# Edge attributes in 1 MB chunks with two buffers, zero fills moved from ScalarE's queue to SyncE's

## The chip, the core and the metric

One NeuronCore of one Trainium2 chip runs the whole program. The metric is the device time of one execution in microseconds (us), first instruction to last. The engines are PE (TensorE), DVE (VectorE), ACT (ScalarE), POOL (GpSimd) and SP (SyncE, which only issues transfers). Transfers run on 16 DMA engines. In the profile, q1 is the queue that SP fills, q10 the one that ACT fills, q0 the one of POOL's indirect transfers. MB is a million bytes in what follows, except for the name "1 MB load", which is 1,048,576 bytes.

## What is computed

A graph network of two layers, 50,000 nodes of 128 features and 25,000 edges, sorted by target. The first layer takes the mean of the edge attributes at each target node, puts it beside the node's features and runs a two-layer MLP:

```
sums   = segment_sum(edge_attr, dst, num_segments=N)
counts = segment_sum(ones, dst, num_segments=N)
agg    = sums / maximum(counts, 1.0)[:, None]
h      = relu(concatenate([x, agg], -1) @ W1 + b1)
x      = layernorm(x + h @ W2 + b2)
```

The second layer is an attention over the same edges, followed by a second layer norm. It is not touched by the change.

## The kernel before

The program has three stages that follow one another, and every engine runs its own list of instructions.

**Edge stage.** The edges lie in 49 groups of 512 (`GROUP`). The attributes stand transposed in DRAM as `attrT[group, feature, edge]`. SP loads one group at a time (256 KB, L255) into one of the four slots of `attr_sb`, each with its own semaphore `attr_in[k]`; the load of group g waits until the scan of group g - 4 is over (`a_scan`, L253). DVE runs one scan per group (L661), which multiplies the running sum by a mask from PSUM and adds the attribute, so that it restarts at each new target. PE transposes the result back (L941), ACT scales it by one over the count and writes it into `rows` (L500), and POOL scatters the rows to `table_scratch` in DRAM by indirect transfers, four per group (L383). Rows of edges that are not the last of their target are skipped by an index out of bounds.

**Zero fills.** Nodes without edges need zeros in `table_scratch`. ACT issues 25 fills from the zeroed tile `mx`: four at the start (`ZFIRST`), then one behind every fourth group (`ZPACE = 4`, L508), and the rest behind its last group (L511). Twenty-four of them write 1,048,576 bytes each (L484). The last one, the tail (L487), writes the remaining 848 rows of 512 bytes from 16 partitions. Scatters and node loads wait for three regions of fills (`zero_out`).

**Node stage.** 98 groups of 512 nodes. SP loads `xn` (the features, L276) and `an` (the means from `table_scratch`, L332), PE transposes both (L960), ACT and DVE split them in high and low parts (`x_hi` at L518 is the first instruction of a group on ACT), PE runs the MLP, and SP stores the result. Four slots each. The first four `xn` loads are issued within the edge stage, at groups 20 to 23, and the `an` loads follow the last attribute load in SP's list. ACT's list holds the whole edge stage, then the remaining fills, then the node stage.

**Attention stage.** Gathers, attention, scatters of the output; it starts when the node stage is over.

In the set-up, SP also writes the biases to DRAM (`bias_d`, L261), loads the weights (L270), writes the reset mask (L287) and waits for `bias_out` before it reads the biases back (L289).

Of the kernel before, what the change touches and what calls it, by code (L numbers as in the profile page):

```python
# [12 lines left out]
P = 128  # L13
NODES = 50000
EDGES = 25000
# [19 lines left out]
ZFIRST = 4  # L35
ZPACE = 4
ZTAIL = 16
# [11 lines left out]
def build(nc, x, attrT, dst_tile, next_tile, src_tile, dst_row, prev_row, first_dst, last_dst, w1, b1, w2, b2, qkv_wT, qkv_b, out_wT,  # L49
# [7 lines left out]
    with ctx:  # L57
        def sb(name, shape, dt=F32):
            return ctx.enter_context(nc.sbuf_tensor(name, shape, dt))

        def sem(name):
            return ctx.enter_context(nc.semaphore(name))
# [47 lines left out]
        xn = sb("xn", [P, 4, TILES, P])  # L110
        an = sb("an", [P, 4, TILES, P])
        xT = sb("xT", [P, 2, GROUP])
        aT = sb("aT", [P, 2, GROUP])
# [64 lines left out]
        s = {n: sem(n) for n in names}  # L178
        attr_in = [sem(f"attr_in{k}") for k in range(4)]
        zero_out = [sem(f"zero_out{k}") for k in range(len(ZREGIONS) - 1)]  # L180
        dst_in = [sem(f"dst_in{k}") for k in range(4)]
# [53 lines left out]
        def stand(eng, gate):  # L235

            eng.sem_inc(s[gate], 1)
# [9 lines left out]
        def _(sp):  # L247
# [30 lines left out]
            def edge_load(g, k, _=None):  # L278
                if not isinstance(g, int) or 4 <= g < EG:
                    attr_load(g, k)  # L280
                if isinstance(g, int) and 20 <= g < 24:
                    x_load(g - 20, k)

            for g in range(4, 8):
                edge_load(g, g % 4)
            sp.wait_ge(s["setup_v"], RESET_MADE)
            sp.dma_start(reset_d.rearrange("(p c) -> p c", p=ER), reset_bf).then_inc(s["masks_out"], 16)  # L287
            sp.wait_ge(s["bias_out"], 16)
            sp.dma_start(bias3[:, :, :], bias_d.rearrange("(k b) f -> k b f", b=2)).then_inc(s["bias_in"], 16)  # L289
            for g in range(8, 24):  # L290
                edge_load(g, g % 4)
            steps(sp, EG, 0, edge_load, begin=24)
            sp.wait_ge(s["masks_out"], 16)

# [23 lines left out]
            def mean_load(g, k):  # L318
# [152 lines left out]
        def _(act):  # L471
# [5 lines left out]
            act.dma_start(bias_row[:, 1, :], out_b).then_inc(s["bias_row_in"], 16)  # L477
            act.wait_ge(s["zeros_set"], 1)

            def zero_fill(z):  # L480
                region = sum(z >= first for first in ZREGIONS[1:])
                base = z * ZSTEP
                if base + ZSTEP <= NODES:
                    act.dma_start(table_d[base:base + ZSTEP, :].rearrange("(p r) f -> p (r f)", p=P), zeros)\  # L484
                        .then_inc(zero_out[region], 16)
                else:
                    act.dma_start(table_d[base:NODES, :].rearrange("(p r) f -> p r f", p=ZTAIL),  # L487
                                  zeros[0:ZTAIL, 0:P].unsqueeze(1).to_broadcast((ZTAIL, (NODES - base) // ZTAIL, P)))\
                        .then_inc(zero_out[region], 16)

            for z in range(ZFIRST):
                zero_fill(z)
            act.wait_ge(s["setup_v"], RCOUNT_MADE)
# [145 lines left out]
        def _(dve):  # L639
# [14 lines left out]

            def sums(g, k, _=None):
                dve.wait_ge(s["a_same"], g + 1)
                dve.wait_ge(attr_in[k], slot_count(g, k, 16))
# [3 lines left out]
                V.tensor_tensor_scan(sumT[:, k, :], banks[MASK_BANKS[k]][:, :], attr_sb[:, k, :], start,  # L661
                                     ALU.mult, ALU.add).then_inc(s["a_scan"], 1)
# [46 lines left out]

            steps(dve, EG, 0, sums, begin=4)  # L710

# [373 lines left out]
```

## Time and profile before

| | us |
|---|---|
| median of 3 runs | 1303.86 (1301.3 to 1305.42) |
| the profiled execution | 1305.95 |
| its span, first to last recorded instruction | 1304.1 |
| PE / DVE / ACT / POOL busy in the span | 1062.2 / 1053.8 / 913.9 / 826.3 |
| zero fills issued, median time from issue to landing | 24 x 1024 KB, 7.4 |
| attribute loads issued, median time from issue to landing | 49 x 256 KB, 4.7 |

All times on the trace are counted from the start of the span. The span is 1.85 us shorter than the execution's own time, which is 2.09 us above the median. A busy share over the whole span says little here, because the three stages have different limits. The stages can be told apart in the 40 slices of the page: the edge stage takes the first three, the node stage reaches slice 22, the attention the rest.

### The profile page before, as it was taken

The numbers are of one execution on the slowest core, as the hardware profiler recorded it, in microseconds if no ns is written. First come the engines' busy times: TensorE is split into PE (matmuls) and PEld (weight loads), VectorE is DVE, ScalarE is ACT, GpSimd is POOL, SyncE is SP. The second block draws the span as 40 slices with busy tenths as digits, with TensorE's granted clock in tenths as the row PEclk, the third lists the DMA queues.
The fourth block names the chain that finished last, engine by engine and source line by source line (L and its number), as shares of the span: only waits on it lengthen the run. The fifth ranks groups of instructions, "written<-read, shape, count | busy, mean of one in ns | idle before, by whom it ended". The sixth has DMA issues, their size and how long they took to land. (4 is left out here: it accounts for less than half of the span.)

```text
span 1304.1 us, 25654 instructions
## 1 busy us (share of the span) xinstructions
PE 1062.2 (81%) x5742; PEld 777.4 (60%) x5742; DVE 1053.8 (81%) x3543; ACT 913.9 (70%) x2104; POOL 826.3 (63%) x797
## 2 busy tenths in 40 slices
PE   4675899999999999999996478888677777777762
PEld 3444678888888888888885244555444444444441
DVE  6672588898898989898989198999878888888872
ACT  3663588989898989898988356666565665655582
POOL 2777777777777732112122754777777777777776
PEclk8776899999999999999999698998998998989975
DMA  8999576677777766565654311111121112121111
GB/s 304 334 344 377 144 228 218 214 222 222 234 223 232 221 212 195 185 194 191 187 192 156 87 46 34 45 46 47 50 54 50 53 52 57 50 55 55 54 41 35
DMA packets 116651, 193.67 MB, mean 149 GB/s; under 512 B 35708, under 2 KB 45506, under 8 KB 113508
## 3 DMA queue, kind: packets, MB, share of 16 engines
q1 hardware_dynamic: 86568, 123.38, 30.3%
q0 software_dynamic: 25088, 43.70, 11.6%
q10 hardware_dynamic: 4924, 25.92, 5.4%
q14 instruction: 59, 0.48, 0.1%
q8 instruction: 12, 0.20, 0.1%
HBM read 97.72 MB, written 102.72 MB: 154 GB/s over the span
## 5 line engine op out<-in xcount | busy, mean ns | idle before, releaser
L390 POOL DMA_INDIRECT rows<-table_scratch,gather_i x196 | 197.2, 1006 | 244.3 <-SPq L358 186.3
L383 POOL DMA_INDIRECT out<-an,out_idx x196 | 221.1, 1128 | 65.3 <-issue 62.2
L390 POOL DMA_INDIRECT attr_sb<-table_scratch,src_idx x196 | 209.9, 1071 | 77.7 <-issue 74.0
L383 POOL DMA_INDIRECT table_scratch<-rows,scatter_i x196 | 194.6, 993 | 75.3 <-issue 55.8
L985 PE MATMUL bank<-w_sb,hT 128*128 128x128 f32 x1568 | 201.1, 281 | 0.0
L985 PEld LDWEIGHTS bank<-w_sb,hT 128*128 128x128 f32 x1568 | 182.4, 191 | 22.2 <-issue 22.2
L534 ACT ACTIVATE o<-o,nb,rs 128x128 f32<-128x128 f32 x392 | 160.8, 487 | 0.0
L585 ACT ACTIVATE xT<-bank 128x512 f32<-128x512 f32 x49 | 29.3, 597 | 165.5 <-PE bank L1007 165.5
L549 ACT ACTIVATE hT<-bank,b_sb 128x512 f32<-128x512 f32 x196 | 122.3, 676 | 5.8 <-PE bank L974 5.8
L541 ACT ACTIVATE x<-x,nb,rs 128x128 f32<-128x128 f32 x294 | 123.1, 487 | 2.6 <-DVE nb L736 2.6
L518 ACT ACTIVATE x_hi<-bank 128x512 fp32r<-128x512 f32 x98 | 58.6, 598 | 85.1 <-PE bank L960 74.9
L1004 PE MATMUL bank<-ident,attr_sb 128*128 128x128 f32 x196 | 34.1, 301 | 81.7 <-DMA attr_sb<-table_scratch,src_idx 81.7
L1004 PEld LDWEIGHTS bank<-ident,attr_sb 128*128 128x128 f32 x196 | 23.6, 149 | 117.6 <-DMA attr_sb<-table_scratch,src_idx 89.5
L974 PE MATMUL bank<-x_hi,w_hi 128*128 128x512 f32 x196 | 85.6, 437 | 0.0
L751 DVE BATCH_NORM_STATS2 st<-x 128x6 f32<-128x128 f32 x392 | 84.6, 278 | 0.0
L733 DVE TENSOR_TENSOR x_lo<-bank,x_hi 128x512 fp32r<-128x512 f32 x98 | 67.6, 690 | 19.5 <-ACT x_hi L518 19.4
L770 DVE BATCH_NORM_STATS2 st<-o 128x6 f32<-128x128 f32 x392 | 82.1, 271 | 0.3
L661 DVE TENSOR_TENSOR_SCAN sumT<-bank,sumT,attr_sb 128x512 f32<-128x512 f32 x48 | 61.6, 1283 | 24.1 <-DMA attr_sb<-attrT 14.6
L577 ACT ACTIVATE an<-xn,nb,rs 128x128 f32<-128x128 f32 x196 | 80.2, 489 | 0.4 <-DVE nb L835 0.4
L856 DVE TENSOR_TENSOR xn<-bank,rows 128x512 f32<-128x512 f32 x49 | 33.9, 691 | 55.3 <-PE bank L1034 54.9
L974 PE MATMUL bank<-a_hi,w_hi 128*128 128x512 f32 x196 | 77.5, 396 | 0.0
L974 PE MATMUL bank<-x_hi,w_lo 128*128 128x512 f32 x196 | 77.2, 394 | 0.0
(139 smaller groups left out, 2798.2 us busy)
## 6 DMA issues: line engine op xcount, KB each, us to landing
xn<-x SPq DMA_DIRECT2D x98, 256.0 KB
an<-table_scratch SPq DMA_DIRECT2D x98, 256.0 KB
table_scratch<-x SPq DMA_DIRECT2D x98, 256.0 KB
out<-o SPq DMA_DIRECT2D x98, 256.0 KB
table_scratch<-mx ACTq DMA_DIRECT2D x24, 1024.0 KB, 7.4
attr_sb<-attrT SPq DMA_DIRECT2D x49, 256.0 KB, 4.7
reset_sb<-reset_scratch SPq DMA_DIRECT2D x49, 128.0 KB
table_scratch<-rows,scatter_i POOLq DMA_INDIRECT x196
```

What stands on the lines that cost most here:

```text
L383: pool.indirect_dma_start(out=target, out_offset=bass.IndirectOffsetOnAxis(ap=index[:, j:j + 1], axis=0), in_=source(j), in_offset=None, b ...
L390: pool.indirect_dma_start(out=target(j), out_offset=None, in_=source, in_offset=bass.IndirectOffsetOnAxis(ap=index[:, j:j + 1], axis=0), b ...
L534: i = nc.scalar.activation(o2[:, m, j, :], o2[:, m, j, :], ACT.Identity, bias=nb2[:, m, j:j + 1], scale=rs2[:, m, j:j + 1])
L541: i = nc.scalar.activation(x1[:, m, j, :], x1[:, m, j, :], ACT.Identity, bias=nb1[:, m, j:j + 1], scale=rs1[:, m, j:j + 1])
L549: i = nc.scalar.activation(hT[:, m % 2, c, :], banks[2 + 2 * (m % 2) + c][:, :], ACT.Relu, bias=b1_sb[:, c:c + 1])
L577: i = nc.scalar.activation(o3[:, m, j, :], z3[:, m, j, :], ACT.Identity, bias=nb3[:, m, j:j + 1], scale=rs3[:, m, j:j + 1])
L661: V.tensor_tensor_scan(sumT[:, k, :], banks[MASK_BANKS[k]][:, :], attr_sb[:, k, :], start, ALU.mult, ALU.add).then_inc(s["a_scan"], 1)
L733: V.tensor_tensor(x_lo[:, k % 2, :], banks[0][:, :], x_hi[:, k % 2, :], ALU.subtract)
L751: i = V.bn_stats(st1[:, kz % 2, j, :], x1[:, kz, j, :])
L770: i = V.bn_stats(st2[:, kr % 2, j, :], o2[:, kr, j, :])
L974: i = T.matmul(bank[:, :], left, right[:, m % 2, :], start=(n == 0), stop=(n == 5))
L985: i = T.matmul(bank[:, j * P:(j + 1) * P], hT[:, m % 2, c, j * P:(j + 1) * P], w2_sb[:, c, :], start=False, stop=(c == 1 and j == TILES - 1))
```

## The change

- The attributes stand in DRAM as 13 chunks of four groups, `attrT[chunk, feature, 2048 edges]`, so that a partition's row of a chunk is 8 KB in place of four rows of 2 KB.
- Chunks are loaded into two buffers in turn: all four slots of `attr_sb` (even chunks) and all four of `an` (odd chunks), which is not otherwise used in the edge stage. Chunk 0 is still loaded as four groups, with the four old semaphores. Chunk 12 has one group only.
- The load of chunk c waits for the scans of chunk c - 2 (`4 * (c - 1)` groups), and not each group for its slot.
- All 25 zero fills are issued by SP, in the same queue as the loads: four behind chunk 1, then two behind each of chunks 2 to 11, and the tail behind chunk 12. None is left on ACT.
- The first four `xn` loads are issued behind chunks 8 to 11.
- The first `an` loads wait for the scans of group 47, since `an` holds chunk 11.
- The scans of DVE and the loads of SP are written out and no longer in a loop.

```diff
-ZPACE = 4
+ZPACE = 2
+CHUNK = 4 * GROUP
+CHUNKS = -(-EPAD // CHUNK)
...
-            def attr_load(g, k):
-                wait(sp, s["a_scan"], g - 3)
-                stand(sp, "gate_sp")
-                sp.dma_start(attr_sb[:, k, :], attrT[bass.ds(g, 1), :, :].rearrange("g p e -> (g p) e"))\
-                    .then_inc(attr_in[k], 16)
+            def zero_fill(z):
...
+            def chunk_load(c):
+                wait(sp, s["a_scan"], 4 * (c - 1))
+                cols = min(CHUNK, EPAD - c * CHUNK)
+                sp.dma_start(attr_chunk[c % 2][:, 0:cols], attrT[c, :, 0:cols]).then_inc(chunk_in[c % 2], 16)
 
             for g in range(4):
-                attr_load(g, g)
+                sp.dma_start(attr_chunk[0][:, g * GROUP:(g + 1) * GROUP], attrT[0, :, g * GROUP:(g + 1) * GROUP])\
+                    .then_inc(attr_in[g], 16)
+            chunk_load(1)
+            sp.wait_ge(s["zeros_set"], 1)
+            for z in range(ZFIRST):
+                zero_fill(z)
...
-            for g in range(8, 24):
-                edge_load(g, g % 4)
-            steps(sp, EG, 0, edge_load, begin=24)
+            for c in range(2, CHUNKS):
+                chunk_load(c)
+                for z in range(ZFIRST + (c - 2) * ZPACE, min(ZFIRST + (c - 1) * ZPACE, ZNUM)):
+                    zero_fill(z)
+                if CHUNKS - 5 <= c < CHUNKS - 1:
+                    x_load(c - CHUNKS + 5, c - CHUNKS + 5)
             sp.wait_ge(s["masks_out"], 16)
...
+            sp.wait_ge(s["a_scan"], 4 * (CHUNKS - 1))
             for q in range(4):
                 mean_load(q, q)
...
-            for z in range(ZFIRST):
-                zero_fill(z)
             act.wait_ge(s["setup_v"], RCOUNT_MADE)
...
-            filled = ZFIRST
             for g in range(1, EG + 1):
                 mean_act(g, g % 4, g // 4)
-                if g % ZPACE == 0 and filled < ZNUM:
-                    zero_fill(filled)
-                    filled += 1
-            for z in range(filled, ZNUM):
-                zero_fill(z)
```

On ACT, the end of the edge stage and the start of the node stage stand in this order before (`table_scratch<-mx` is a zero fill, the one of 848 rows is the tail, `rows` the means, `x_hi` the first step of a node group):

```order
L500 ACTIVATE rows<-bank,rcount_t 128x128 x16
L484 DMA table_scratch<-mx 128x2048
L500 ACTIVATE rows<-bank,rcount_t 128x128 x4
L484 DMA table_scratch<-mx 128x2048 x8
L487 DMA table_scratch<-mx 848x1x128
L518 ACTIVATE x_hi<-bank 128x512
L519 ACTIVATE a_hi<-bank 128x512
```

In the changed program the same place of ACT's list is this, with the set-up's last load ahead of it:

```order
L492 DMA bias_row<-out_b 1x128
L500 ACT_TABLE_LOAD
L500 ACTIVATE rows<-bank,rcount_t 128x128 x196
L512 ACTIVATE x_hi<-bank 128x512
L513 ACTIVATE a_hi<-bank 128x512
```

The nine fills between the last mean and the first `x_hi` are gone from ACT, and so are the sixteen ahead of them.

On SP, the changed program has this at the set-up and the first chunk after it (`an<-attrT` and `attr_sb<-attrT` are chunks 1 and 2):

```order
L273 DMA attr_sb<-attrT 128x512 x4
L270 DMA an<-attrT 128x2048
L260 DMA table_scratch<-mx 128x2048 x4
L280 DMA bias_scratch<-bias_part 1x768
...
L298 DMA reset_scratch<-hT 98x256
L300 DMA bias<-bias_scratch 3x256
L270 DMA attr_sb<-attrT 128x2048
L260 DMA table_scratch<-mx 128x2048 x2
L270 DMA an<-attrT 128x2048
```

The write of the biases now stands behind five transfers of 1 MB in one queue, and chunk 2 behind the read that waits for this write.

At the end of the edge stage SP's list in the changed program reads:

```order
L270 DMA an<-attrT 128x2048
L260 DMA table_scratch<-mx 128x2048 x2
L295 DMA xn<-x 128x512
L270 DMA attr_sb<-attrT 128x512
L263 DMA table_scratch<-mx 848x1x128
L333 TENSOR_LOAD needs_i
L333 ISA x2
L346 DMA an<-table_scratch 128x512
```

The tail fill stands between chunk 12 and the first `an` load, in the queue of both.

## Rows read from the trace of the kernel before

**Rows 1.** The page: slices of the span, DMA share in tenths, GB/s.
```profile
DMA  8999576677777766565654311111121112121111
GB/s 304 334 344 377 144 228 218 214 222 222 234 223 232 221 212 195 185 194 191 187 192 156 87 46 34 45 46 47 50 54 50 53 52 57 50 55 55 54 41 35
```

**Rows 2.** Busy time by stretch: engines, granted clock, DMA share, GB/s, from the windows view.
```profile
0.00:8.00 8.00, 1.82 (x9) 1.17 (x9) 3.56 (x8) 0.00 (x0) 1.07 (x8) 1.00 0.65 159
8.00:20.00 12.00, 3.08 (x15) 2.15 (x14) 10.77 (x25) 0.00 (x0) 2.48 (x5) 1.00 1.02 417
20.00:100.00 80.00, 54.11 (x275) 37.32 (x273) 56.18 (x45) 53.67 (x188) 57.03 (x59) 0.72 0.95 332
104.00:128.00 24.00, 13.67 (x67) 11.46 (x68) 3.87 (x6) 5.77 (x11) 18.52 (x19) 0.66 1.02 395
```

**Rows 3.** The tile attr_sb: the scans and what they waited for.
```profile
L661 DVE TENSOR_TENSOR_SCAN sumT<-bank,sumT,attr_sb x48: 1282/1283/1284, 10.1 to 100.5; 128x512 f32<-128x512 f32 x48
  DMA attr_sb<-attrT: 17.7, 14
DMA to landing us min/median/max: 2.9/4.7/7.2
```

**Rows 4.** DMA queues, 26 to 100 us: packets, MB, share of 16 engines.
```profile
q1 hardware_dynamic: 6549, 11.93, 49.2%
q10 hardware_dynamic: 1552, 11.27, 39.4%
q0 software_dynamic: 1790, 1.55, 6.7%
```

**Rows 5.** DMA queues, 104 to 128 us.
```profile
q10 hardware_dynamic: 1152, 8.42, 89.0%
q0 software_dynamic: 531, 0.78, 9.6%
```

**Rows 6.** Timeline of ACT from 102.9 us: start, duration, what ran, idle before.
```profile
102.97 0.34 ACTq L484 DMA_DIRECT2D table_scratch<-mx  x1
104.66 8.17 ACTq L484 DMA_DIRECT2D table_scratch<-mx  x6
112.86 1.33 ACTq L487 DMA_DIRECT2D table_scratch<-mx  x1
114.23 0.60 ACT L518 ACTIVATE x_hi<-bank 128x512 fp32r<-128x512 f32 x1 [10.13 <-issue]
118.27 0.60 ACT L518 ACTIVATE x_hi<-bank 128x512 fp32r<-128x512 f32 x1 [2.96 <-PE bank L960]
```

**Rows 7.** Timeline of ACT, the later starts of a node group.
```profile
123.32 0.60 ACT L518 ACTIVATE x_hi<-bank 128x512 fp32r<-128x512 f32 x1
128.94 0.60 ACT L518 ACTIVATE x_hi<-bank 128x512 fp32r<-128x512 f32 x1 [1.91 <-PE bank L960]
141.18 0.60 ACT L518 ACTIVATE x_hi<-bank 128x512 fp32r<-128x512 f32 x1 [8.22 <-PE bank L960]
148.69 0.60 ACT L518 ACTIVATE x_hi<-bank 128x512 fp32r<-128x512 f32 x1 [1.49 <-PE bank L960]
154.59 0.60 ACT L518 ACTIVATE x_hi<-bank 128x512 fp32r<-128x512 f32 x1 [1.32 <-PE bank L960]
```

**Rows 8.** Timeline of PE: the transposes of node groups 0 and 4.
```profile
104.15 1.12 PE L960 MATMUL bank<-ident,xn 128*128 128x128 f32 x4 [1.23 <-ACT rows L500]
105.06 1.06 PE L960 MATMUL bank<-ident,an 128*128 128x128 f32 x4
139.18 1.11 PE L960 MATMUL bank<-ident,xn 128*128 128x128 f32 x4 [5.22 <-DMA xn<-x]
```

**Rows 9.** Timeline of SP: the load of xn for node group 4.
```profile
128.84 0.33 SPq L276 DMA_DIRECT2D xn<-x  x1
```

**Rows 10.** DMA queues, 130 to 138 us.
```profile
q10 hardware_dynamic: 857, 0.59, 63.2%
```

**Rows 11.** Timeline of SP, the set-up: the write of the biases.
```profile
11.59 0.25 SPq L261 DMA_DIRECT2D bias_scratch<-bias_part  x1
```

More of the change, by code:

```diff
@@ L111, in build @@
         an = sb("an", [P, 4, TILES, P])
+        attr_chunk = [attr_sb[:, :, :].rearrange("p a e -> p (a e)"), an[:, :, :, :].rearrange("p a j f -> p (a j f)")]
         xT = sb("xT", [P, 2, GROUP])
@@ L179, in build @@
         attr_in = [sem(f"attr_in{k}") for k in range(4)]
+        chunk_in = [sem(f"chunk_in{k}") for k in range(2)]
         zero_out = [sem(f"zero_out{k}") for k in range(len(ZREGIONS) - 1)]
@@ L250, in _ @@
             sp.dma_start(ident[:, :], ident_c).then_inc(s["ident_in"], 16)
-            def attr_load(g, k):
-                wait(sp, s["a_scan"], g - 3)
-                stand(sp, "gate_sp")
-                sp.dma_start(attr_sb[:, k, :], attrT[bass.ds(g, 1), :, :].rearrange("g p e -> (g p) e"))\
-                    .then_inc(attr_in[k], 16)
-            for g in range(4):
-                attr_load(g, g)
+            def zero_fill(z):
+                region = sum(z >= first for first in ZREGIONS[1:])
+                base = z * ZSTEP
+                if base + ZSTEP <= NODES:
+                    sp.dma_start(table_d[base:base + ZSTEP, :].rearrange("(p r) f -> p (r f)", p=P), zeros)\
+                        .then_inc(zero_out[region], 16)
+                else:
+                    sp.dma_start(table_d[base:NODES, :].rearrange("(p r) f -> p r f", p=ZTAIL),
+                                  zeros[0:ZTAIL, 0:P].unsqueeze(1).to_broadcast((ZTAIL, (NODES - base) // ZTAIL, P)))\
+                        .then_inc(zero_out[region], 16)
+            def chunk_load(c):
+                wait(sp, s["a_scan"], 4 * (c - 1))
+                cols = min(CHUNK, EPAD - c * CHUNK)
+                sp.dma_start(attr_chunk[c % 2][:, 0:cols], attrT[c, :, 0:cols]).then_inc(chunk_in[c % 2], 16)
+            for g in range(4):
+                sp.dma_start(attr_chunk[0][:, g * GROUP:(g + 1) * GROUP], attrT[0, :, g * GROUP:(g + 1) * GROUP])\
[4 more added lines that the diff above has]
+                zero_fill(z)
             sp.wait_ge(s["setup_c"], 5)
@@ L276, in x_load @@
                 sp.dma_start(xn[:, k, :, :], node_rows(x, g)).then_inc(node_in[k], 16)
[L278 to L284, printed above, removed]
-                edge_load(g, g % 4)
             sp.wait_ge(s["setup_v"], RESET_MADE)
@@ L477, in _ @@
             act.dma_start(bias_row[:, 1, :], out_b).then_inc(s["bias_row_in"], 16)
[L478 to L489, printed above, removed]
-            for z in range(ZFIRST):
-                zero_fill(z)
             act.wait_ge(s["setup_v"], RCOUNT_MADE)
@@ L653, in _, with sums @@
             V.memset(eps[:, :], EPS).then_inc(s["consts_set"], 1)
-            def sums(g, k, _=None):
+            def sums(g, k):
+                c = g // 4
                 dve.wait_ge(s["a_same"], g + 1)
-                dve.wait_ge(attr_in[k], slot_count(g, k, 16))
+                if c == 0:
+                    dve.wait_ge(attr_in[k], 16)
+                else:
+                    dve.wait_ge(chunk_in[c % 2], 16 * (c // 2 + c % 2))
                 wait(dve, s["a_back"], g - 3)
@@ L660, in sums @@
                 start = 0.0 if isinstance(g, int) and g == 0 else sumT[:, (k - 1) % 4, GROUP - 1:GROUP]
-                V.tensor_tensor_scan(sumT[:, k, :], banks[MASK_BANKS[k]][:, :], attr_sb[:, k, :], start,
+                V.tensor_tensor_scan(sumT[:, k, :], banks[MASK_BANKS[k]][:, :], attr_chunk[c % 2][:, k * GROUP:(k + 1) * GROUP], start,
                                      ALU.mult, ALU.add).then_inc(s["a_scan"], 1)
@@ L708, in _ @@
             V.tensor_scalar(needs_i[:, :], banks[6][0:1, 0:4 * P], 1.0, None, ALU.max).then_inc(s["needs_made"], 1)
-            steps(dve, EG, 0, sums, begin=4)
+            for g in range(4, EG):
+                sums(g, g % 4)
             dve.wait_ge(s["weights_in"], 16 * 8)
@@ L1062 @@
     src_p = np.concatenate([src, np.zeros(pad, src.dtype)])
-    attr_p = np.concatenate([np.asarray(edge_attr_128), np.zeros((pad, P), np.float32)])
+    attr_p = np.concatenate([np.asarray(edge_attr_128), np.zeros((CHUNKS * CHUNK - EDGES, P), np.float32)])
     head = np.arange(P) // HD
     ins = {
-        "x": x, "attrT": attr_p.reshape(EG, GROUP, P).transpose(0, 2, 1),
+        "x": x, "attrT": attr_p.reshape(CHUNKS, CHUNK, P).transpose(0, 2, 1),
         "dst_tile": dst_p.reshape(ET, P).T, "next_tile": next_p.reshape(ET, P).T, "src_tile": src_p.reshape(ET, P).T,
```

1 line of the change is left out of this document (removed).

## Prediction

> **What bounds the kernel now.** I read the page's slices first, to see where the transfers are the limit, then the windows of the first 130 us, then the timelines of ACT, PE and SP where the edge stage hands over to the node stage. In the slices the 16 DMA engines are over 80% busy only in the first four of 40, that is until 130 us; from the fifth slice on they have room [rows 1]. The change edits nothing behind that point, so the question is when the node stage reaches its steady pace, and everything later moves with it.
>
> Within the edge stage DVE, ACT and POOL are each busy for about 55 of the 80 us between 20 and 100, while the DMA engines are busy for 95% and move 332 GB/s [rows 2]. Forty-eight scans of 1.283 us need 62 us, and DVE stood still 17.7 us for attribute loads [rows 3]. So the edge stage already runs at the pace of the transfers, not of an engine. The last scan starts at 100.5 us and ends at 101.8.
>
> Then comes the handover. ACT issues nine fills between 102.97 and 114.2; its queue is full, each one holds it for about 1.36 us, and the first `x_hi` starts at 114.23, after 10.13 us in which ACT computed nothing [rows 6]. PE had the transposes of node group 0 ready at 105.06 + 1.06 = 106.1 [rows 8]. This is what the change takes away: 114.2 - 106.1 = 8.1 us. A second loss follows. Groups start at 114.23, 118.27, 123.32 and 128.94, but group 4 only at 141.18 [rows 6, 7], because its `xn`, issued at 128.84, landed so late that PE started its transposes at 139.18 [rows 8, 9], behind the fills and above all behind the tail fill. From group 5 at 148.69 the pace is 5.90 us a group (148.69 to 154.59) [rows 7].
>
> To compare the two kernels I need one number for the start. Without the second loss group 5 would stand 4.04 + 5.05 + 5.62 + 5.90 + 5.90 = 26.5 us behind the first `x_hi`. Counted back from 148.69, the node stage of the kernel before starts **as if at 122.2 us**. What the changed kernel's first `x_hi` stands at against 122.2 is the change in time, if its ramp has no second loss.
>
> **What it does to the transfers.** The bytes stay the same, their order does not. Before, nine of 25 fills ran beside the start of the node stage. Now all of them stand ahead of it in one queue. The scans of chunk 12 and the first `an` loads can't come before nearly everything has gone through. So the end of the edge stage is bytes over rate.
>
> *Start to chunk 2.* By 8 us 8 x 0.159 = 1.27 MB have moved, and then 417 GB/s flow until 20 us [rows 2]. The queue ahead of the biases' write holds, by the shapes, 0.57 MB of set-up, 2.10 MB of chunks 0 and 1 and 4.19 MB of fills, together 6.86 MB: (6.86 - 1.27) / 0.417 = 13.4 us, so 21.4 us. Before, this write was issued at 11.59 [rows 11] and had no fill ahead of it in its queue. SP now waits for its landing. The shortest load took 2.9 us from issue to landing [rows 3], of which 0.65 are 0.26 MB at 400 GB/s; I take 2 us for the landing, half a microsecond for the read of the biases and 2 us until chunk 2's data move: 26 us. The weights (0.79 MB, 2 us) fill part of the gap, so the engines stand still for about 2.5 us. Bounds: nothing to 4 us. What hides this from the scans is chunk 1, which is there by then.
>
> *Chunk 2 to chunk 12.* Ten chunks 10.49 MB, the short one 0.26, twenty fills 20.97, four `xn` loads 1.05. The scatters moved 1.55 MB in the 74 us from 26 to 100 and 0.78 MB in the 24 us from 104 to 128 [rows 4, 5]; 86 us of them are 1.9 MB. The sum is 34.7 MB. The rate is the number that decides. Nothing in this trace loads in rows of 8 KB, so it is bounded. From below: the mixed 332 GB/s of the edge stage [rows 2]. From above: 417, the stretch from 8 to 20 us with fills queued, loads beside them and no scatters [rows 2]. The nearest row is 104 to 128 us, where a full queue of 8 KB fills runs beside the scatters: 395 GB/s [rows 2]. Why the stage stays below it can be read from the queues. From 26 to 100 q1's packets of 1.8 KB (11.93 MB in 6549) cost 49.2% of 16 engines, which is 328 GB/s while they ran (11.93 MB over 0.492 x 74 us); q10's large ones give 11.27 MB over 0.394 x 74 us = 387 [rows 4]. With rows of 8 KB the loads should cost like the fills: 11.93/328 - 11.93/387 = 5.5 us saved. The idle 5% goes too, since the queue is never empty. I take 400 GB/s, near the 395 and a little above it because the scatters are thinner here (22 GB/s against 32 in that window). 34.7 / 0.400 = 86.8 us, so chunk 12's data are through at **112.8 us**. Bounds: 83.2 us (109.2) and 104.5 us (130.5).
>
> The Trainium skill, "DMA: Bandwidth & Descriptors", section "Where 436 GB/s comes from", says that about 358 GB/s on the HBM side bind transfers between HBM and SBUF. The trace has 417 and 395 over 12 and 24 us, so it does not agree here. By that figure the stretch would be 97 us, an estimate, and chunk 12 through at 123.
>
> *Two buffers.* A chunk's load waits for the scans two chunks back, and the two fills stand behind it in SP's list. When chunk c lands, the queue still holds two fills, chunk c + 1 and two more fills, 5.24 MB or 13 us at 400. The four scans take 4 x 1.38 = 5.5 us. So the wait ends 7.5 us before the queue is empty and costs nothing. It would decide only if scans took over 13 us a chunk.
>
> *Chunk 12 to the first `x_hi`.* The tail fill stands in front of the first `an` load. Between 130 and 138 us q10 held 857 packets, nearly only the tail's 848, for 0.632 x 8 x 16 = 81 engine-us [rows 10]. That is 5.1 us on 16 engines without a gap, and about 7.5 as it ran. I take 7. Then 0.7 us for 0.26 MB of `an`, 1.5 for its landing, 2.0 for the transposes (104.15 to 106.12) [rows 8]: 112.8 + 11.2 = **124.0 us**. Beside it runs the path through the last scan: landing 1.5, scan 1.3, then 2.35 until PE is at the transposes (101.8 to 104.15) [rows 3, 8], 2.0 for them, 7.2 in all, hidden. If the tail cost nothing, this path would set 120.0.
>
> *ACT's side.* Gone are the nine fills, 11.2 us with the last means between them; their worth is in the comparison with 122.2. The sixteen earlier ones cost ACT 0.34 us each under idle time. POOL's scatters follow their own pace, and their waits for zeros stay early, since regions are filled sooner. DVE's scans and PE's masks are the same work.
>
> **Sum.** 124.0 - 122.2 = +1.8 us. Against the profiled execution 1305.95 + 1.8 = 1307.8; against the median, 1303.86 + 1.8 = **1305.7 us**. What the measurement can tell from no change is about 0.3%, 3.9 us: from 1299.9 to 1307.8.
>
> **Rivals.**
>
> *The rate does not rise* (slower). Loads and fills alternate in one queue, where before two queues kept the engines supplied, and the long rows gain nothing. For it: the mixed stage had only 332 [rows 2], the same mix of bytes. Against it: 417 in a mix of both, and 387 against 328 by packet [rows 2, 4]. At 332 chunk 12 is through 17.7 us later, at 1323; at 360, 34.7 / 0.360 = 96.4 us, 9.6 later, 1315. It decides from 390 GB/s downward, where the time passes 1307.8. The skill's 358 would end at about 1316, an estimate.
>
> *The tail is hidden and the queue runs full* (faster). Before, the tail may have looked long because two queues fought over it. At 417 and with the tail at no cost, `x_hi` stands at 109.2 + 7.2 = 116.4: 5.8 us earlier, 1298. With only the rate it is 3.6 earlier than forecast, 1302. For it: the stretch from 8 to 20 us. Against it: scatters weigh on the queue later.
>
> *The change doesn't remove the second loss.* Something else than fills held `xn` of group 4, such as SP's own order. Then group 5 is again 8 us late (148.69 - 114.23 - 26.5) and the time is 1313.7. Against it: the load was issued at 128.84 and landed 10 us later, and DMA is what PE waited for [rows 8, 9].
>
> **How the numbers follow.** Forecast with a rate from 385 to 415 and a tail of 5 to 7.5 us: 0.57, 1301 to 1309. Faster rival 0.18, around 1298 to 1300. Rate at 385 or below 0.18, 1309 to 1323. Second loss stays, 0.07. Range 1298 to 1316: it leaves out the slow half of the slower rival and what lies beyond the hidden tail. Of the forecast's 0.57, about 0.11 lie above 1307.8 and 0.03 below 1299.9; of the faster rival 0.16 lie below. Faster by over 0.3%: 0.19; within: 0.46; slower: 0.35.
>
> **What would show it.** No fill on ACT, and no idle of 10 us ahead of its first `x_hi`. Chunk period (3.15 MB plus scatters) 8 us; DMA share near 1 and 400 GB/s from 26 to 112 us; DVE waiting for loads in nearly every chunk; last scan starting near 114 and first `x_hi` near 124; PE then waiting for `an`; group 5 about 26.5 us after group 0; stages behind unchanged. A last scan later than 118 means the rate was too high in this text, a scan before 111 the reverse. A gap over 4 us ahead of chunk 2, or stalls of DVE with chunks landed, would mean a wait that I cost at nothing.

## The result and the profile after

| | us |
|---|---|
| before, median | 1304.64 (1301.3 to 1305.91, 4 runs) |
| changed, median | 1344.38 (1342.02 to 1346.49, 4 runs) |
| ratio | 1.0308, 95% interval 1.0279 to 1.0337 |
| profiled execution of the changed kernel | 1346.49, its span 1344.7 |

The changed kernel is 40 us slower, where 1.8 us slower was forecast, and the time lies far outside the range of 1298 to 1316. The spans differ by 1344.7 - 1304.1 = 40.6 us. The page of the changed kernel, the lines that answer to [rows 1], with busy times and two DMA queues (packets, MB, share of 16 engines):

```profile
PE 1077.1 (80%) x5742; PEld 786.3 (58%) x5742; DVE 1052.6 (78%) x3543; ACT 914.9 (68%) x2104; POOL 827.8 (62%) x797
...
DMA  8996476656766755655655321112111122111211
GB/s 312 411 401 217 128 229 210 223 198 208 225 200 203 229 174 166 196 168 169 195 171 179 131 55 38 37 47 47 48 51 52 51 54 56 52 55 55 53 41 35
...
q1 hardware_dynamic: 86136, 148.98, 33.6%
...
q14 instruction: 88, 0.72, 0.2%
```

The slices show that the transfers did what they should: 401 GB/s in the third slice, and 217 already in the fourth. What is new stands in the node stage, slices 6 to 22: single slices of 174, 166, 168 GB/s where the kernel before had above 180, and q14, the queue that fetches instructions, has 88 packets where it had 59.

**The edge stage.** The windows of the changed kernel, to be held against [rows 2] (columns as there):

```profile
26.00:100.00 74.00, 46.20 (x216) 32.16 (x214) 42.32 (x33) 41.30 (x147) 56.29 (x58) 0.65 1.01 399
100.00:112.00 12.00, 5.36 (x24) 3.81 (x24) 5.55 (x5) 4.58 (x16) 9.25 (x10) 0.69 1.01 386
112.00:120.00 8.00, 4.76 (x18) 3.15 (x18) 4.71 (x4) 4.57 (x16) 5.11 (x6) 0.50 0.66 138
```

From 26 to 100 us the DMA engines are always busy and move 399 GB/s; the forecast took 400. SyncE's list in the set-up and at the end of the stage, with the last scans of VectorE in a second fence:

```profile
13.57 0.24 SPq L280 DMA_DIRECT2D bias_scratch<-bias_part  x1
...
23.96 0.36 SPq L270 DMA_DIRECT2D attr_sb<-attrT  x1
...
107.42 0.34 SPq L270 DMA_DIRECT2D attr_sb<-attrT  x1
107.80 0.83 SPq L263 DMA_DIRECT2D table_scratch<-mx  x1
119.54 7.18 SPq L346 DMA_DIRECT2D an<-table_scratch  x5
```

```profile
111.58 5.53 DVE L659 TENSOR_TENSOR_SCAN sumT<-bank,sumT,an 128x512 f32<-128x512 f32 x4 [4.20 <-DMA an<-attrT]
120.51 1.28 DVE L659 TENSOR_TENSOR_SCAN sumT<-bank,sumT,attr_sb 128x512 f32<-128x512 f32 x1 [3.40 <-DMA attr_sb<-attrT]
```

Chunk 2 was issued at 23.96 us; the forecast's steps give 23.9. At 112 us most of the queue is through, as forecast (112.8), but in the 8 us behind it the engines still carry a share of 0.66, and the last scan waits 3.40 us for chunk 12. The first steps of the node groups on ScalarE, against [rows 6, 7]:

```profile
126.20 0.60 ACT L512 ACTIVATE x_hi<-bank 128x512 fp32r<-128x512 f32 x1 [2.06 <-PE bank L959]
...
140.65 0.60 ACT L512 ACTIVATE x_hi<-bank 128x512 fp32r<-128x512 f32 x1 [1.91 <-PE bank L959]
146.56 0.60 ACT L512 ACTIVATE x_hi<-bank 128x512 fp32r<-128x512 f32 x1 [1.91 <-PE bank L959]
152.48 0.59 ACT L512 ACTIVATE x_hi<-bank 128x512 fp32r<-128x512 f32 x1
```

The first `x_hi` starts at 126.20, 2.2 us behind the forecast's 124.0, and no fill stands ahead of it in ScalarE's list. The ramp is 26.3 us to group 5 (152.48) with no second loss. Group 5 is 152.48 - 148.69 = 3.8 us later than before. **The part of the program that the forecast was about costs 3.8 us.**

**The node stage** holds the rest. The last group's `x_hi` starts at 734.8 where it started at 694.2 before: from group 5 on, the stage is 582.3 us long and not 545.5, 36.8 us more. 3.8 + 36.8 = 40.6, the whole difference. The starts of groups 31 to 34 on ScalarE, and VectorE at the same time:

```profile
312.17 0.60 ACT L512 ACTIVATE x_hi<-bank 128x512 fp32r<-128x512 f32 x1 [0.61 <-PE bank L959]
...
318.16 0.60 ACT L512 ACTIVATE x_hi<-bank 128x512 fp32r<-128x512 f32 x1 [0.69 <-PE bank L959]
...
325.19 1.26 ACT L535 ACTIVATE x<-x,nb,rs 128x128 f32<-128x128 f32 x3 [4.04 <-DVE nb L735]
...
328.35 0.60 ACT L512 ACTIVATE x_hi<-bank 128x512 fp32r<-128x512 f32 x1 [0.75 <-PE bank L959]
...
335.03 0.60 ACT L512 ACTIVATE x_hi<-bank 128x512 fp32r<-128x512 f32 x1 [1.39 <-PE bank L959]
```

```profile
318.13 0.13 DVE L782 SCALAR_TENSOR_TENSOR nb<-mv,rs 128x4 f32<-128x4 f32 x1
322.15 0.69 DVE L724 TENSOR_TENSOR x<-bank,xn 128x512 f32<-128x512 f32 x1 [3.90 <-issue]
...
324.39 0.69 DVE L732 TENSOR_TENSOR x_lo<-bank,x_hi 128x512 fp32r<-128x512 f32 x1 [1.46 <-issue]
```

Group 32 still starts 5.99 us behind group 31. Then VectorE, behind its last instruction at 318.13, stands still for 3.90 us with "issue" as the reason, that is, nothing in the trace released it, and for 1.46 us two instructions later. ScalarE waits 4.04 us for `nb` from VectorE, and group 33 starts 10.19 us after group 32. The same happens behind groups 24, 40, 48 and so on up to 88: nine times, eight groups apart, and eight groups are one pass of the node loop. What VectorE waited for between 260 and 700 us (total, times, longest), first in the changed kernel, then in the kernel before:

```profile
DVE x L724 <- issue: 30.5, 9, 3.9
DVE rs L728 <- ACT sd L517: 27.7, 50, 1.3
DVE x_lo L732 <- issue: 13.6, 9, 1.7
```

```profile
DVE rs L729 <- ACT sd L523: 35.2, 74, 0.6
DVE x L725 <- issue: 2.5, 9, 0.3
```

Where there were 2.5 us in nine pieces there are 44 us in 18. The instruction queue in the same stretch, kernel before and changed:

```profile
q14 instruction: 5, 0.04, 0.0%
```

```profile
q14 instruction: 48, 0.39, 0.3%
```

Five fetches against 48, in blocks of about 8 KB (0.39 MB in 48). The 43 more are four or five in each of nine passes. So the theory is that VectorE's node loop is fetched anew in every pass. The loop itself is the same code, 270 instructions. What the change did was to write out the scans ahead of it, and so it moved the loop in VectorE's list. The rival is that SyncE's list or the transfers hold VectorE up and the fetches only go along.

### The profile page after: what moved, and what is told of

Read it like the earlier page. It is cut to its first block and busy times, and to the rows that moved or that the text cites. A ratio compares the mean times of both kernels' runs of the same rounds, so it can differ in the third digit from the quotient of the medians.

```text
span 1344.7 us, 25442 instructions
## 1 busy us (share of the span) xinstructions
PE 1077.1 (80%) x5742; PEld 786.3 (58%) x5742; DVE 1052.6 (78%) x3543; ACT 914.9 (68%) x2104; POOL 827.8 (62%) x797
## 5 line engine op out<-in xcount | busy, mean ns | idle before, releaser
L724 DVE TENSOR_TENSOR x<-bank,xn 128x512 f32<-128x512 f32 x98 | 67.0, 684 | 35.2 <-issue 30.5
L500 ACT ACTIVATE rows<-bank,rcount_t 128x128 f32<-128x128 f32 x196 | 55.1, 384 | 46.6 <-PE bank L940 46.4
L959 PE MATMUL bank<-ident,xn 128*128 128x128 f32 x392 | 62.2, 283 | 28.4 <-DVE a_lo L739 18.1
L940 PE MATMUL bank<-ident,sumT 128*128 128x128 f32 x196 | 49.2, 399 | 40.8 <-DVE sumT L659 38.9
```

What stands on the lines that cost most here:

```text
L724: V.tensor_tensor(x1[:, kz, :, :].rearrange("p j f -> p (j f)"), banks[6 + kz % 2][:, :], xn[:, kz, :, :].rearrange("p j f -> p (j f)"), A ...
L959: i = T.transpose(banks[bank][:, j * P:(j + 1) * P], src[:, k, j, :], ident[:, :])
```

## Experiments on the node stage

The places in this section are counted in the built program, all instructions of VectorE, waits and register operations included. A block is 128 instructions, because a fetch is 8 KB and the Trainium skill, "Runtime: NRT & Kernel Launch", section "Instruction fetch mechanics", gives 16 KiB for 256 instructions, so 64 bytes each. A constant number of instructions that the count doesn't have may stand ahead, so only differences between places count.

**a_loop: the scans of VectorE in a loop again, all else as changed.**

```diff
...
-            for g in range(4, EG):
-                sums(g, g % 4)
+            _half = [0]
+            steps(dve, EG, 0, sums, begin=4)
```

(In the loop the parity of the chunk is that of the half of the pass, and the value waited for comes from a register.)

> The changed kernel with one thing undone: the scans of VectorE for groups 8 to 47 stand in a loop of eight groups again, as before the change. SyncE's queue, the chunks and the fills are those of the changed kernel. In the built program the loop of VectorE's node stage then begins at its instruction 488, as before, instead of 569. Theory A (instruction fetch: where VectorE's node loop lies in its instruction stream decides whether it is fetched again in every pass): the stall of 3 to 4 us in every eighth group is gone, and the time is that of the kernel before plus the 3.8 us of the later start, about 1308 us. Theory B (the stalls come from the transfers or from SyncE's new list, and VectorE only shows them): the time stays near 1344. Theory C (half of each: unrolled code costs, wherever it lies): the same as A here, so this run alone does not tell A from C.

Measured: 1306.91 us, ratio 0.9995 (0.9963 to 1.0028). VectorE's waits and the instruction queue from 260 to 700 us:

```profile
DVE rs L736 <- ACT sd L517: 35.0, 74, 0.5
DVE x L732 <- issue: 2.5, 9, 0.3
```

```profile
q14 instruction: 5, 0.04, 0.0%
```

As in the kernel before. The stalls hang on VectorE's own list; SyncE's list, chunks and fills, which stayed as changed, have no part in them. The rival falls.

**b_pad81: the kernel before with 81 idle instructions on VectorE.**

```diff
             steps(dve, EG, 0, sums, begin=4)
+            for _ in range(162):
+                dve.wait_ge(s["consts_set"], 1)
```

(Two waits make one instruction.)

> The kernel before, with nothing changed but 81 idle instructions of VectorE (each a wait for a semaphore that has long been set) between its scans and its node stage, where it sits idle for some 10 us. They move its node loop from instruction 488 to 569, where it stands in the changed kernel. Theory A: a stall of 3 to 4 us in every eighth node group, 9 or 10 of them, so 1304 plus some 36 us, about 1340; the edge stage and its transfers as before. Theory B (transfers): within 0.3% of 1304. Theory C (unrolled scans cost by themselves): 1304, too.

Measured: 1345.68 us, ratio 1.0299 (1.0256 to 1.0342). The same two views:

```profile
DVE x L727 <- issue: 24.7, 7, 3.7
DVE x_lo L735 <- issue: 13.7, 9, 1.7
```

```profile
q14 instruction: 48, 0.39, 0.4%
```

(Two more of the nine waits of `x`, 9.0 us together, the profile puts down to PE.) Nothing but the place was changed, and the 81 idle instructions that change it run once, ahead of the loop. The 48 fetches are there, and so are the 40 us, with the scans still in their loop. Its node groups 0 and 5 start at 115.25 and 148.79, where the kernel before has 114.23 and 148.69, so the edge stage has no share in it.

**a_pad47 and a_pad16: the changed kernel with 47 and 16 idle instructions between its scans.**

```diff
             for g in range(4, EG):
+                for _ in range(2 * (16 // (EG - 4) + (1 if g - 4 < 16 % (EG - 4) else 0))):
+                    dve.wait_ge(s["consts_set"], 1)
                 sums(g, g % 4)
```

> The changed kernel with 47 idle instructions of VectorE, one behind each scan, where it waits for loads anyway. The node loop moves from instruction 569 to 616, which lies as the 488 of the kernel before does against blocks of 128 instructions (one fetch of 8 KB, at 64 bytes each): both are 104 past a block's start by the built program's count. Theory A with blocks of 128: stalls gone, about 1308. Theory A with blocks of 256 or with another rule: may stay at 1344. Theory B: 1344.

> The changed kernel with 16 idle instructions of VectorE: node loop at instruction 585, 73 past a block of 128. Theory A in its narrow form (a loop of 270 instructions takes three blocks of 128 in most places and four only when it begins in the last 13 of one, and a fourth block is too many): the changed kernel's place is one of few bad ones, and 16 further on the stalls are gone, about 1308. Theory A in a wide form (half of all places are bad): may stay at 1344. Theory B: 1344.

Measured: 1308.6 us, ratio 0.9998 (0.9972 to 1.0025), and 1307.39 us, ratio 0.9996 (0.9973 to 1.0019). The wait in a_pad16 that answers to the 30.5 us above:

```profile
DVE x L726 <- issue: 2.7, 9, 0.3
```

Sixteen instructions that do nothing win back the 3%, and the scans are still unrolled, so unrolling costs nothing by itself. The result fits a changed kernel that lies at one of few bad places.

**a_pad4, a_pad10 and b_pad73: where the bad places begin and end.** The edits are those of a_pad16 and b_pad81 with other counts.

> The changed kernel with 4 idle instructions of VectorE: node loop at instruction 573 of the built program, 61 past a block of 128. Places 57 (the changed kernel) and, for the attention's loop of the same length, 55 are refetched in every pass; 73, 104, 8 and 24 are not. If a loop of 270 may take three blocks of 128 but not four, the bad places are a run of 13. With 55 and 57 in it, 61 is bad if the run begins at 49 or later. Bad: about 1344; good: about 1307. Either is possible by this theory; with b_pad73 (49) and a_pad10 (67) it measures the run. If half of all places were bad (a run of 64 or more), at least two of the three would be bad.

> The changed kernel with 10 idle instructions of VectorE: node loop 67 past a block of 128. A run of 13 bad places that holds 55 and 57 ends at 67 at the latest, so most probably good: about 1307 us, and 5 or 6 instruction fetches between 260 and 700 us in place of 48. Bad only if the run is just 55 to 67.

> The kernel before with 73 idle instructions of VectorE: node loop at instruction 561, 49 past a block of 128. Bad (about 1344) if the run of 13 begins at 45 to 49; good (1304 to 1307) if it begins at 50 to 55. If 61 is bad, this one must be good or the run is exactly 49 to 61; if 61 is good, this one may be either. A bad 49 together with a bad 67 would break the theory of four blocks.

Measured: a_pad4 1373.07 us, ratio 1.0528 (1.0476 to 1.0579); a_pad10 1308.69, ratio 1.0027 (1.0007 to 1.0046); b_pad73 1306.55, ratio 1.0014 (0.9999 to 1.0029). Together:

| kernel | node loop begins at | past a block of 128 | instruction fetches, 260 to 700 us | ratio |
|---|---|---|---|---|
| b_pad73 | 561 | 49 | 6 | 1.0014 |
| changed | 569 | 57 | 48 | 1.0308 |
| b_pad81 | 569 | 57 | 48 | 1.0299 |
| a_pad4 | 573 | 61 | 44 | 1.0528 |
| a_pad10 | 579 | 67 | 6 | 1.0027 |
| a_pad16 | 585 | 73 | 6 | 0.9996 |
| before | 488 | 104 | 5 | 1 |
| a_pad47 | 616 | 104 | 5 | 0.9998 |

Bad are 57 and 61, good are 49, 67, 73 and 104. That is what one expects of a loop of 270 that may touch three blocks of 128 but not four: 3 x 128 - 270 = 114, so it touches four only when it begins in the last 13 places of a block, and a run of 13 fits between 49 and 67. The places of the node loop alone would fit blocks of 256 with two kept just as well (2 x 256 - 270 = 242, again a run of 13). What speaks for 128 is the size of a fetch and the attention's loop on VectorE, also 270 long, in its fetches from 800 to 1250 us: 26 in the kernel before (it begins at 1335, 55 past a block), 26 in a_loop (the same place) and 27 in a_pad47 (1463, again 55), but 11 in the changed kernel and in a_pad16 (1416 and 1432, 8 and 24 past), and 10 to 12 in all others. 1335 and 1463 lie 128 apart and are both refetched. That those fetches are this loop's is inferred from its place. There no cost can be seen: from the last `x_hi` to the end the kernel before took 609.9 us, the changed one, without these fetches, 609.9 as well, a_pad47 610.2 and a_pad16 607.1.

I had not forecast a price for the place; that a_pad4 would stand near 1344 was wrong. Its price is 1.7 times that of the changed kernel (5.3% against 3.1%), with no more fetches:

```profile
327.19 0.69 DVE L726 TENSOR_TENSOR x<-bank,xn 128x512 f32<-128x512 f32 x1 [6.36 <-issue]
```

That is 6.36 us of standing still at once, in the pass where the changed kernel has 3.90 and 1.46. Over the two group starts behind the jump a pass loses 6.1 to 7.5 us against two times 5.9, where the changed kernel loses 2.9 to 5.1. Why four instructions further on it costs that much more is open.

**a_half: the loop made shorter at the same place.**

```diff
-        def steps(eng, total, lag, body, begin=0):
+        def steps(eng, total, lag, body, begin=0, UNROLL=UNROLL):
...
-            steps(dve, NG, 6, node_dve)
+            steps(dve, NG, 6, node_dve, UNROLL=4)
```

> The changed kernel with no idle instructions, and with one number changed: VectorE's node loop holds four node groups per pass and not eight. It then has 138 instructions in place of 270 and begins at 441, which is 57 past a block of 128, the same place as the changed kernel's 569. If what costs is that a pass does not fit into what the engine keeps (three blocks of 128 and the one fetched ahead), a loop of this length touches two blocks at this place, is not fetched again, and the time is that of a_pad10 and a_pad16, about 1307. If what costs is the place itself (where the loop begins or the jump lands in a block), or the unrolled scans ahead of it, the stall comes in every pass, now in every fourth group: 20 or more stalls, 1344 or above.

Measured: 1308.43 us, ratio 1.0007 (0.9983 to 1.0032), and between 260 and 700 us five fetches and:

```profile
DVE x L726 <- issue: 7.4, 18, 0.4
```

At 57 past a block a loop of 138 instructions is not fetched again, though it jumps back twice as often. So the place where the loop begins is not enough: length and place together decide, which fits the count of blocks that a pass touches.

The section of the Trainium skill named above says that the engine holds two pages of 16 KiB and that a taken branch to a target outside them forces a fetch ahead of execution. The stall and its cause agree with the trace. The size of a block does not: here it is about 8 KB, and the runs fit four blocks kept, of which one is the next one fetched ahead. That last number is inferred from the run of bad places; no trace shows which blocks are kept.

## Experiments on the edge stage

All of these carry the 16 idle instructions of a_pad16. The yardstick is a_pad16, and group 5's `x_hi` beside the time.

**a16_rows_2k: is it the rows of 8 KB?**

```diff
-                cols = min(CHUNK, EPAD - c * CHUNK)
-                sp.dma_start(attr_chunk[c % 2][:, 0:cols], attrT[c, :, 0:cols]).then_inc(chunk_in[c % 2], 16)
+                for j in range(min(CHUNK, EPAD - c * CHUNK) // GROUP):
+                    sp.dma_start(attr_chunk[c % 2][:, j * GROUP:(j + 1) * GROUP], attrT[c, :, j * GROUP:(j + 1) * GROUP])\
+                        .then_inc(chunk_in[c % 2], 16)
```

(The scans' waits count four transfers for a chunk instead of one.)

> As a_pad16, but each chunk is loaded by four transfers of 256 KB with rows of 2 KB. Queue, waits and buffers are those of the changed kernel. It tells what made the edge stage's rate rise from 332 to 400 GB/s. If it is the length of the rows, the 12.85 MB of loads cost as in the kernel before (328 against 387 GB/s while they run), the stage is 5 to 6 us longer and the first x_hi stands about 5 us later than in a_pad16. If it is the queue that is never empty, the difference is below 2 us.

Measured: 1307.56 us, ratio 1.0016 (0.9994 to 1.0037), group 5 at 152.19 against 154.18. Windows of this kernel and, in the second fence, of a_pad16:

```profile
26.00:60.00 34.00, 20.89 (x106) 15.01 (x105) 20.05 (x17) 19.54 (x71) 26.06 (x27) 0.76 1.00 383
60.00:85.00 25.00, 15.80 (x71) 10.96 (x70) 14.75 (x13) 13.56 (x49) 18.90 (x21) 0.64 1.02 400
```

```profile
26.00:60.00 34.00, 21.83 (x111) 15.46 (x110) 21.15 (x18) 20.55 (x74) 26.04 (x27) 0.72 1.00 399
60.00:85.00 25.00, 13.55 (x64) 9.70 (x64) 13.44 (x11) 12.07 (x43) 19.18 (x20) 0.70 1.02 403
```

With rows of 2 KB the engines move 383 and 400 GB/s; with 8 KB 399 and 403. Only the first stretch differs, and the stage is not longer: the long rows add next to nothing. By the expectation that leaves the queue that is never empty as what raised the rate from 332. a16_spread below does not bear this out.

**a16_tail_first: the tail fill behind chunk 2.**

```diff
                 chunk_load(c)
+                if c == 2:
+                    zero_fill(ZNUM - 1)
-                for z in range(ZFIRST + (c - 2) * ZPACE, min(ZFIRST + (c - 1) * ZPACE, ZNUM)):
+                for z in range(ZFIRST + (c - 2) * ZPACE, min(ZFIRST + (c - 1) * ZPACE, ZNUM - 1)):
```

> The changed kernel with 16 idle instructions of VectorE (as in a_pad16, so that its node loop is not fetched anew), and the tail fill issued first behind chunk 2 and not last behind chunk 12. In the changed kernel the last packets of chunk 12 stood next to the tail, and the chunk landed at about 120 us, where the bulk of the queue was through at 113. Theory D (the tail delays chunk 12 and the handover): first x_hi 3 to 5 us earlier than in a_pad16, at about 121 to 123 us. Theory E (the 16 DMA engines are simply not equally fast, and the last to finish sets the landing; the tail's work only moves ahead of it): first x_hi within 1 us of that of a_pad16.

Measured: 1309.32 us, ratio 1.0032 (1.0011 to 1.0052). The first `x_hi` stands at 124.31, where a_pad16 has 128.23. That looks like theory D. But the kernels with the changed kernel's edge stage have it at 122.78 (a_pad47), 123.03 (a_half), 125.50 (a_pad10), 125.98 (a_loop) and 126.20 (changed), so 3.9 us lie within what one profile differs from the next, and the times show no gain. The wait of the last scan for chunk 12 is the shortest here, 1.04 us against 2.40 to 4.91 in the others, which speaks for a small share of the tail in it. Whether the tail or unequal DMA engines held chunk 12 back stays open.

**a16_fills_act: chunks alone, the fills back on ScalarE.** `zero_fill` and its calls stand on ScalarE as before the change: four at the start, one behind every fourth group, the rest behind the last.

```diff
+            filled = ZFIRST
             for g in range(1, EG + 1):
                 mean_act(g, g % 4, g // 4)
+                if g % 4 == 0 and filled < ZNUM:
+                    zero_fill(filled)
+                    filled += 1
```

> As a_pad16, but the zero fills are back on ScalarE, as before the change: four at the start, one behind every fourth group, nine behind the last. Only the loads are in chunks. If the fills' place decides: the edge stage ends near 90 to 95 us (25 MB fewer nine fills, at 400 GB/s), then ScalarE again stands 8 to 10 us in its own queue before the first x_hi, and the node stage loses time to the fills up to its fourth group as in the kernel before. Since the bytes until then are the same, node group 5 stands within 3 us of a_pad16's, and the time within 0.3% of it. If ScalarE's freedom from fills is worth something by itself, this kernel is 5 us or more slower than a_pad16.

Measured: 1301.67 us, ratio 0.9978 (0.9951 to 1.0004). ScalarE at the start of the node stage, groups 0 and 5:

```profile
110.29 0.60 ACT L517 ACTIVATE x_hi<-bank 128x512 fp32r<-128x512 f32 x1 [8.52 <-issue]
...
144.20 0.60 ACT L517 ACTIVATE x_hi<-bank 128x512 fp32r<-128x512 f32 x1 [1.79 <-PE bank L966]
```

The last scan ended at 99.4 us (90 to 95 had been expected) instead of 123.8, the first `x_hi` came 18 us earlier than in a_pad16, and then, as in the kernel before, node group 4 was 11.46 us behind group 3 for want of its load. Group 5 stands at 144.20, 10 us ahead of a_pad16's, where 3 us at most had been expected, and 4.5 ahead of the kernel before [rows 7]. Each against the runs of the kernel before beside it, the ratios are 0.9978 and, for a_pad16, 0.9996 (0.9973 to 1.0019); the intervals overlap. To free ScalarE from its fills brought no gain that these runs show. With all of them ahead of the node stage, the bytes cost about as much as the stall had.

The queues of this kernel from 26 to 85 us, as in [rows 4], say more on the rate. SyncE's q1 holds the loads, now with rows of 8 KB, ScalarE's q10 the fills:

```profile
q1 hardware_dynamic: 1606, 9.69, 52.2%
q10 hardware_dynamic: 1262, 9.29, 37.5%
```

While they ran, the loads moved 9.69 MB / (0.522 x 59 us) = 315 GB/s and the fills 9.29 / (0.375 x 59) = 420. With rows of 8 KB the loads still cost more per byte than the fills.

**a16_spread: only the early fills ahead of the node stage.** The first fills as changed, then one behind each chunk; the last ten behind the loads of node groups 2 to 15, on SyncE.

```diff
+LATE_FILLS = (2, 4, 5, 7, 8, 10, 11, 13, 14, 15)
...
                 chunk_load(c)
-                for z in range(ZFIRST + (c - 2) * ZPACE, min(ZFIRST + (c - 1) * ZPACE, ZNUM)):
-                    zero_fill(z)
+                zero_fill(ZFIRST + c - 2)
...
                     mean_load(g + 1, (k + 1) % 4)
+                if isinstance(g, int) and g in LATE_FILLS:
+                    zero_fill(ZFIRST + CHUNKS - 2 + LATE_FILLS.index(g))
```

> As a_pad16, with eleven fills behind the chunks (one each, until chunk 12) and the last ten, the tail among them, spread over the first 16 node groups in SyncE's list behind the load of the means. If the edge stage is bound by bytes alone, 10 MB less ahead of its end make it 25 us shorter: first x_hi near 100 us. If the DMA engines' free share in the node stage (0.7 busy at 223 GB/s) holds the fills, most of it stays: 15 to 25 us faster than the kernel before, about 1285. If they delay the loads of the node groups as before, the gain is given back: within 0.5% of 1304.

Measured: 1296.36 us, ratio 0.9916 (0.9878 to 0.9953). It beats both kernels, by 0.8% or 11 us the one before, where 15 to 25 us had been expected. Its windows, and groups 0 and 5:

```profile
26.00:60.00 34.00, 23.28 (x128) 15.89 (x126) 24.41 (x20) 23.56 (x85) 26.06 (x27) 0.80 0.96 335
60.00:85.00 25.00, 17.75 (x86) 12.47 (x87) 18.38 (x15) 16.38 (x59) 19.08 (x20) 0.72 0.99 339
100.00:140.00 40.00, 36.06 (x201) 29.73 (x201) 19.20 (x61) 21.54 (x47) 30.55 (x32) 0.85 0.60 196
140.00:200.00 60.00, 54.63 (x328) 45.15 (x327) 46.49 (x224) 45.01 (x110) 35.20 (x36) 0.94 0.85 290
```

```profile
106.20 0.60 ACT L514 ACTIVATE x_hi<-bank 128x512 fp32r<-128x512 f32 x1 [2.06 <-PE bank L963]
...
132.49 0.59 ACT L514 ACTIVATE x_hi<-bank 128x512 fp32r<-128x512 f32 x1
```

Group 5 starts at 132.49, 16.2 us before the kernel before. The first two windows also bear on the rate: the loads and fills stand in one queue, the rows are 8 KB long, the DMA engines are busy for 96 and 99%, and still they move 335 and 339 GB/s. What sets this kernel and a_pad16 apart there is one fill for each chunk instead of two. Six of the kernels fall into two groups by this: with one fill (the kernel before, a16_fills_act, a16_spread) 326 to 357 GB/s in these two windows, with two (changed, a_pad16, a16_rows_2k) 383 to 403. So a full queue alone does not raise the rate, and more fills to a load go with a higher one. Why is not shown.

From 140 to 200 us the DMA engines are busy for 85%, and there half of the lead is given back. Group 12 starts 11.57 us behind group 11, because PE waits for its `xn`:

```profile
178.65 1.12 PE L963 MATMUL bank<-ident,xn 128*128 128x128 f32 x4 [4.55 <-DMA xn<-x]
```

Most of this gap is not new: in the other kernels group 12 is 7.9 to 9.8 us behind group 11 too (7.97 in the kernel before), and that is open. From group 5 to the last the stage is 553.2 us long here and 545.5 before, 7.7 us more, nearly all of it at groups 11 to 16. The last `x_hi` is at 685.7 against 694.2, 8.5 us ahead. The bytes at 400 GB/s had promised 25: the lower rate took a part, and the loads that waited beside the late fills another.

## Why the prediction was wrong

- **What bounds the kernel now: wrong in one sentence.** "The change edits nothing behind that point, so the question is when the node stage reaches its steady pace, and everything later moves with it." This is the step that failed. The text of the node stage was not edited, its place in VectorE's list was. The scans that stood in a loop of 37 instructions were written out, the node loop moved by 81 instructions, and each of its nine jumps back now waits for its own code. That is 36.8 of the 40.6 us, where the prediction expected "stages behind unchanged". It said that "DVE's scans and PE's masks are the same work" and gave the writing out no price and no rival. The count of VectorE's instructions ahead of the loop could have been had from the two built programs; that 57 past a block is a bad place could not be read from the profile of before, but that one of its two loops of 270 was fetched anew in every pass could have made one ask: 26 fetches in its attention stage against 5 in most of its node stage.
- **The rate: right in size, by luck in part.** 400 GB/s was taken, 399 measured. "With rows of 8 KB the loads should cost like the fills" did not hold up: in a16_fills_act they cost 315 against 420 GB/s, and rows of 2 KB in the changed kernel's queue are as fast as rows of 8 KB. "The idle 5% goes too, since the queue is never empty" is too little: 332 over 0.95 is 349, and a16_spread moved 335 to 339 at a share of 0.96 to 0.99. The row of 395 that the forecast leaned on was one of fills and scatters without loads. That two fills to a load would come near it was not reasoned.
- **Start to chunk 2: right.** SyncE waited for the biases' write and issued chunk 2 at 23.96.
- **Two buffers: right.** VectorE waits for the load of nearly every chunk, 2.2 to 4.3 us each time, so the loads set the pace and not the scans.
- **Chunk 12 to the first `x_hi`: 2.2 us too early, and another path.** The tail was to delay the `an` loads and with them `x_hi` until 124.0. In fact chunk 12's landing came late, and the path through the last scan, priced at 120.0, set 126.2: 120.51 + 1.3 + 2.4 + 2.0. PE's transposes of group 0 waited for this path and not for `an`:

```profile
124.19 1.12 PE L959 MATMUL bank<-ident,xn 128*128 128x128 f32 x4 [1.23 <-ACT rows L500]
```

  A last scan later than 118 was to mean a rate taken too high. It began at 120.51 with the rate as taken, so that sign misleads.
- **The second loss: right, it is gone.** Group 4 follows group 3 after 5.91 us.
- **The sum without the loop's place.** With the place repaired the ratio is 0.9995 (a_loop), 0.9996 (a_pad16), 0.9998 (a_pad47), 1.0007 (a_half) and 1.0027 (a_pad10, 1.0007 to 1.0046), where 1.0014 (1305.7 over 1303.86) was forecast. So the handover came out near the forecast in total, with its rate partly by luck and its last step by another path. What decided the time was not among the rivals. (The chance of slower adds up to 0.36, not 0.35, which changes nothing.)

## What to carry to other kernels

Whenever code is added, removed or unrolled on an engine ahead of a loop, look at where the loop comes to lie and how many instruction blocks a pass touches; idle "issue" stalls once per pass, together with a growing count of instruction fetches, are the sign, and a few idle instructions or a shorter body the cure. By the count of blocks a body of 257 instructions or fewer can't touch four blocks anywhere (an estimate from the run of 13; tried was one of 138 at one place). And before transfers are moved ahead of a stage to relieve an engine, add up bytes over rate: what was hidden beside the next stage is now paid ahead of it, and it can be better to leave the part that nobody waits for where there is room, as in a16_spread, which won 0.8% so.

## What the runs showed of the hardware

- VectorE's instructions are fetched in blocks of about 8 KB. A loop of 270 instructions ran without fetches at 49, 67, 73 and 104 past a block of 128 and was fetched again in every pass (four or five blocks) at 57 and 61. A pass then lost 2.9 to 5.1 us at 57 in the changed kernel (the two group starts behind the jump, less two times 5.9) and 6.1 to 7.5 us at 61.
- The price depends on the stage: 36.8 us in nine passes of the node stage, none that can be seen in the attention stage (609.2 to 610.2 us with the fetches, 606.0 to 610.4 without), where VectorE waits 41.6 us for PE between 800 and 1250 us in the kernel before. That this slack hides the fetches was not tested.
- With two fills of 1 MB to 1 MB of loads in one full queue the engines moved 399 to 403 GB/s with rows of 8 KB, and 383 to 400 with rows of 2 KB. With one fill to 1 MB of loads they moved 335 to 339 in one queue at a share of 0.96 to 0.99, and 326 to 357 in two queues.
